# A four-layer graph network on one core: edge features loaded by ScalarE's queue in the typed layer, and 20 blocks of typed rows made during the in-degree count

## The diff under test

Three things change. Staging holds the typed rows alone: the adjacency stage no longer loads edge features, and its staged rows shrink from 192 to 128 floats. In the typed layer every group's edge features are loaded by ScalarE's DMA queue, and SyncE's queue loads only staged typed rows, so that a staged group comes in two transfers. The first 20 blocks of typed rows are made during the in-degree count, spread over its 101 steps, and stored by ScalarE's queue; the other 29 stay in the slot stage. The copy of the edge features in the build waits for the node rows, and is written in pieces of 25 rows.

```diff
@@ -60,7 +60,7 @@
 SPER = 10
 DIRECT = tuple(n * TURN // (TURN - STAGED) for n in range(TURN - STAGED))
 ROWW = D + FE
-SROW = U * ROWW
+SROW = U * D
 EPS = 1e-5
 MIN_NORM = 1e-15
 MAX_NORM = 1.0 - 0.004
@@ -375,6 +375,57 @@
         def along_t(v, n):
             return v.rearrange("p (g t) -> p g t", t=TU).unsqueeze(2).to_broadcast([P, TG, n, TU])
 
+        EARLY = 20
+
+        def turned(act, b, b0):
+
+            act.wait_ge(s_xT, b + 1)
+            if b >= b0 + 2:
+                act.wait_ge(s_m, b - 1)
+            act.copy(xTs[b % 2], ps[2][:, 0:P]).then_inc(s_xTe, 1)
+
+        def relus(act, b, b0):
+
+            act.wait_ge(s_m, b + 1)
+            if b >= b0 + 2:
+                act.wait_ge(s_z, b - 1)
+            for t in range(T):
+                made = act.activation(mTs[b % 2][:, t * P:(t + 1) * P], ps[3][:, t * P:(t + 1) * P], ACT.Relu,
+                                      bias=beT[:, t:t + 1])
+            made.then_inc(s_me, 1)
+
+        def rows_out(act, b):
+
+            act.wait_ge(s_z, b + 1)
+            at_least(act, s_mst[b % MZ], 16 * (b // MZ))
+            act.copy(zrows[b % MZ][:, 0:T * D], ps[4][:, 0:T * D]).then_inc(s_ze, 1)
+            act.copy(zrows[b % MZ][:, T * D:KINDS * D].rearrange("p (k c) -> p k c", k=2),
+                     psum[:, 6 * 512:8 * 512].rearrange("p (k c) -> p k c", k=2)[:, :, 0:T * D]).then_inc(s_ze, 1)
+
+        def turn_x(pe, b, b0):
+
+            if b > b0:
+                pe.wait_ge(s_xTe, b)
+            pe.transpose(ps[2][:, 0:P], X[:, b * D:(b + 1) * D], ident).then_inc(s_xT, 1)
+
+        def messages(pe, b, b0):
+
+            pe.wait_ge(s_xTe, b + 1)
+            if b > b0:
+                pe.wait_ge(s_me, b)
+            for t in range(T):
+                made = pe.matmul(ps[3][:, t * P:(t + 1) * P], weT[:, t * D:(t + 1) * D], xTs[b % 2], start=True, stop=True)
+            made.then_inc(s_m, 1)
+
+        def typed_out(pe, b):
+
+            pe.wait_ge(s_me, b + 1)
+            at_least(pe, s_ze, 2 * b)
+            for t, to in enumerate((ps[4], ps[6], ps[7])):
+                made = pe.matmul(to[:, 0:T * D], mTs[b % 2][:, t * P:(t + 1) * P], wnT[:, (t + 1) * T * D:(t + 2) * T * D],
+                                 start=True, stop=True)
+            made.then_inc(s_z, 1)
+
         in_count = ps[5][:, 0:NB]
         out_count = ps[5][:, 64:64 + NB]
 
@@ -401,7 +452,10 @@
                 sp.dma_start(edge_fields[tail, :].rearrange("(p u) r -> p (u r)", u=U), fillf).then_inc(s_pads, 16)
                 sp.dma_start(edge_feats[tail, :].rearrange("(p u) r -> p (u r)", u=U), fille).then_inc(s_pads, 16)
                 sp.dma_start(by_place[E:BROWS, :], fillf[0:BROWS - E, 0:NF]).then_inc(s_pads, 16)
-                sp.dma_start(edge_feats[FRONT:FRONT + E, :], attr).then_inc(s_feats, 16)
+                sp.wait_ge(s_x, 32)
+                assert E % (2 * 25) == 0
+                sp.dma_start(edge_feats[FRONT:FRONT + E, :].rearrange("(a b r) f -> b a (r f)", a=2, r=25),
+                             attr.rearrange("(a b r) f -> b a (r f)", a=2, r=25)).then_inc(s_feats, 16)
                 spots = marks.rearrange("(p c) o -> p (c o)", p=P)
                 width = MARKS // P
                 for c0 in range(0, width, U * FE):
@@ -459,6 +513,16 @@
                 act.wait_ge(s_wT, T + T * (T + 1) + 2)
                 act.copy(w3ew[:, :], ps[6][0:FE, 0:D]).then_inc(s_wTe, 1)
                 act.wait_ge(s_x, 32)
+                for j in range(EARLY + 2):
+                    if j < EARLY:
+                        turned(act, j, 0)
+                    if 1 <= j < EARLY + 1:
+                        relus(act, j - 1, 0)
+                    if j >= 2:
+                        b = j - 2
+                        rows_out(act, b)
+                        act.wait_ge(s_ze, 2 * b + 2)
+                        act.dma_start(typed_msgs[b * P:(b + 1) * P, :], zrows[b % MZ]).then_inc(s_mst[b % MZ], 16)
 
             @block.tensor
             def _(pe):
@@ -477,17 +541,24 @@
                 pe.wait_ge(s_wTe, T + 4)
 
 
-                def ins(i, more=TB):
-                    for j in range(more):
-                        hist_sum(pe, in_count, i * TB + j, j % 2, opens=isinstance(i, int) and i + j == 0,
-                                 closes=isinstance(i, int) and i * TB + j == HB - 1)
-                in_steps(pe, PAIRS, ins)
-                ins(PAIRS, DST_REST)
+                pe.wait_ge(s_x, 32)
+                done = 0
+                for n in range(HB):
+                    hist_sum(pe, in_count, n, n % 2, opens=n == 0, closes=n == HB - 1)
+                    while done < (n + 1) * (EARLY + 2) // HB:
+                        if done < EARLY:
+                            turn_x(pe, done, 0)
+                        if 1 <= done < EARLY + 1:
+                            messages(pe, done - 1, 0)
+                        if done >= 2:
+                            typed_out(pe, done - 2)
+                        done += 1
 
                 pe.wait_ge(s_tot, 1)
                 pe.matmul(ps[2][:, 0:NB], before[:, :], indeg, start=True, stop=True).then_inc(s_pref, 1)
                 pe.matmul(ps[2][:, 64:64 + NB], ones[:, :], indeg, start=True, stop=True).then_inc(s_pref, 1)
                 pe.wait_ge(s_end, 1)
+                pe.wait_ge(s_ze, 2 * EARLY)
                 pe.transpose(ps[4][0:NB, 0:P], ends, ident).then_inc(s_endT, 1)
                 pe.transpose(ps[4][0:NB, P:2 * P], steps_, ident).then_inc(s_endT, 1)
                 pe.wait_ge(s_past, 1)
@@ -982,8 +1053,8 @@
                 sp.dma_start(same_row[:, 0:CHUNKS].rearrange("o (p j) -> (o p) j", j=JB), same[0:CP, :]).then_inc(s_same_st, 16)
                 sp.dma_start(same_row[:, CHUNKS:OVR], zeros[0:1, :]).then_inc(s_same_st, 16)
                 for n in range(GB):
-                    if 3 <= n < NB + 3:
-                        b = n - 3
+                    b = EARLY + n - 3
+                    if EARLY <= b < NB:
                         sp.wait_ge(s_ze, 2 * b + 2)
                         sp.dma_start(typed_msgs[b * P:(b + 1) * P, :], zrows[b % MZ]).then_inc(s_mst[b % MZ], 16)
                     if n == MARK_LOAD:
@@ -1142,77 +1213,40 @@
                     at_least(act, s_slot_st[k], 16 * (n // 2))
                     act.copy(tabs[:, k, 0:3, :], ps[k][:, 0:3 * SLOTS].rearrange("p (r g) -> p r g", r=3)).then_inc(s_slot_e, 1)
 
...
                 for n in range(GB + 1):
                     if n < GB:
                         pick(n)
                     if n >= 1:
                         store(n - 1)
-                        if n - 1 < NB:
-                            turned(n - 1)
-                    if 2 <= n < NB + 2:
-                        message(n - 2)
-                    if 3 <= n < NB + 3:
-                        rows(n - 3)
+                    b = EARLY + n
+                    if EARLY <= b - 1 < NB:
+                        turned(act, b - 1, EARLY)
+                    if EARLY <= b - 2 < NB:
+                        relus(act, b - 2, EARLY)
+                    if EARLY <= b - 3 < NB:
+                        rows_out(act, b - 3)
 
             @block.tensor
             def _(pe):
                 def outs(j0, j1):
                     for j in range(j0, j1):
                         hist_sum(pe, out_count, HB + j, (HB + j) % 2, opens=j == 0, closes=j == HB - 1)
...
                 outs(0, AHEAD)
                 for n in range(GB):
                     k = n % 2
-                    if n < NB:
-                        turn(n)
+                    b = EARLY + n
+                    if b < NB:
+                        turn_x(pe, b, EARLY)
                     pe.wait_ge(s_sb_st, n + 1)
                     pe.wait_ge(s_slw_st, n + 1)
                     at_least(pe, s_slot_w, n - 1)
                     for r, st in enumerate((sl_st, sb_st, w_st)):
                         last = pe.transpose(ps[k][:, r * SLOTS:(r + 1) * SLOTS], st[:, k * SLOTS:(k + 1) * SLOTS], ident)
                     last.then_inc(s_slot_T, 1)
-                    if 1 <= n < NB + 1:
-                        message(n - 1)
-                    if 2 <= n < NB + 2:
-                        rows(n - 2)
+                    if EARLY <= b - 1 < NB:
+                        messages(pe, b - 1, EARLY)
+                    if EARLY <= b - 2 < NB:
+                        typed_out(pe, b - 2)
                     outs(*shares[n])
 
 
@@ -1307,24 +1340,12 @@
                 sp.dma_start(pairs4[:, g, :, :], edge_pairs[bass.ds(first[g - g0], GE), :]
                              .rearrange("(p u) r -> p u r", u=U)).then_inc(s_pairs_in[h], 16)
 
-        def feats_part(sp, i, h):
-
-            c0, c1 = part(i, h)
-            if c0 == c1:
-                return
-            first = registers(mybir.EngineType.SP, start_staged, i * SPER + c0, c1 - c0, E + FRONT)
-            at_least(sp, s_sst[h], i * 16)
-            for c in range(c0, c1):
```

(56 more changed lines are left out.)

## The program it belongs to

```python
x = layernorm(x + L0(x, W_e, b_e, W_n, b_n, src, dst, edge_type, node_type))
x = layernorm(x + L1(x, weight, bias, (src, dst), edge_weight))     # weighted sum of rows
x = layernorm(x + L2((src, dst), x))                                # degree-normalised sum
x = layernorm(x + L3(x, edge_attr, src, dst, weight, weight_edge, bias))

def L0(x, ...):                                  # the typed layer
    parts = [relu(x)]
    for t in range(3):
        msg = relu(x[src] @ W_e[t].T + b_e[t])
        msg = where(edge_type == t, msg, 0)
        parts.append(segment_sum(msg, dst, N))
    agg = concatenate(parts, axis=1)             # N x 512
    out = where(node_type == t, agg @ W_n[t].T + b_n[t]) for each t
    return out + x

def L3(x, ...):                                  # needs segment_sum(edge_attr @ weight_edge, dst)
    m = edge_attr @ weight_edge + x[src]
    agg = segment_sum(m, dst, N) * clip(deg, 1) ** -0.5
    return relu(agg @ weight + bias)
```

## The kernel as it stood

| | before |
|---|---|
| time, median of 3 | 5,078.31 us (5,077.43 to 5,086.81) |
| the profiled execution's own time | 5,076.16 us |
| its span in the trace | 5,074.3 us |
| mean granted TensorE clock | 0.898 |
| busy: TensorE, VectorE, ScalarE, GpSimd | 74%, 64%, 26%, 39% of the span |
| moved by DMA | 1,297.27 MB, mean 256 GB/s |
| direct and staged loads of edge features | 456 of 128 KB |

### Its profile

How to read it: one execution, slowest core, us unless ns; L and a number is a source line. 1 busy time by engine, 2 the same in 40 slices (tenths; PEclk the granted TensorE clock), 3 DMA queues, 4 the chain that set the end, 5 groups by cost and what they waited for, 6 DMA issues and landing times. The chain is left out here.

```text
span 5074.3 us, 99492 instructions
## 1 busy us (share of the span) xinstructions
PE 3734.5 (74%) x38930; PEld 2726.4 (54%) x38930; DVE 3253.4 (64%) x4529; ACT 1312.4 (26%) x3164; POOL 1981.4 (39%) x2050
## 2 busy tenths in 40 slices
PE   4457755555565565645888886499998699989997
PEld 3345655555555555545777775255555244444444
DVE  7886898888888888875777766666666400230022
ACT  0015666655565555640000002100001100010000
POOL 0051277777777777745777773000000003000300
PEclk6558898989988889888999998799999899989998
DMA  9636789999999999997777785488885467656664
GB/s 310 229 104 223 274 302 341 341 339 342 341 345 334 338 345 343 347 238 237 228 227 228 227 228 123 184 305 305 303 305 202 152 204 227 199 164 202 212 191 140
DMA packets 710811, 1297.27 MB, mean 256 GB/s; under 512 B 367385, under 2 KB 512429, under 8 KB 701261
## 3 DMA queue, kind: packets, MB, share of 16 engines
q1 hardware_dynamic: 579516, 823.86, 50.0%
q10 hardware_dynamic: 60300, 314.88, 16.2%
q0 software_dynamic: 70576, 152.66, 11.7%
HBM read 814.90 MB, written 529.03 MB: 265 GB/s over the span
## 5 line engine op out<-in xcount | busy, mean ns | idle before, releaser
L1460 PE MATMUL psum<-big 128*128 128x98 bf16 x7936 | 928.3, 215 | 694.9 <-DVE big L1441 486.4
L1411 POOL DMA_INDIRECT big<-typed_msgs,big x1216 | 1150.4, 946 | 513.2 <-issue 333.9
L1460 PEld LDWEIGHTS psum<-big 128*128 128x128 bf16 x7936 | 790.4, 100 | 749.9 <-DVE big L1441 521.2
L2111 PE MATMUL psum<-big 128*128 128x512 bf16 (+1 forms) x4704 | 992.6, 374 | 82.4 <-DMA big<-adj 82.4
L1461 PE MATMUL psum<-big 128*128 128x49 bf16 x7936 | 914.2, 197 | 1.8 <-issue 1.6
L1462 PE MATMUL psum<-big 128*128 128x49 bf16 x7936 | 909.8, 190 | 1.3 <-issue 1.2
L1462 PEld LDWEIGHTS psum<-big 128*128 128x128 bf16 x7936 | 839.8, 106 | 3.4 <-issue 3.4
L1461 PEld LDWEIGHTS psum<-big 128*128 128x128 bf16 x7936 | 795.3, 100 | 0.6 <-issue 0.5
L2111 PEld LDWEIGHTS psum<-big 128*128 128x128 bf16 x4704 | 460.5, 98 | 606.0 <-DMA big<-adj 82.9
L1696 PE MATMUL psum<-big 128*128 128x192 f32 x3648 | 647.6, 333 | 122.8 <-DMA big<-typed_msgs,big 110.0
L1921 PE MATMUL psum<-big 128*128 128x416 f32 x1984 | 656.5, 494 | 63.5 <-DVE big L1955 62.4
(11 more groups left out here) (320 smaller groups left out, 2743.3 us busy)
## 6 DMA issues: line engine op xcount, KB each, us to landing
wadj<-big ACTq DMA_DIRECT2D x248, 784.0 KB
big<-wadj SPq DMA_DIRECT2D x124, 1568.0 KB, 7.1
big<-adj SPq DMA_DIRECT2D x210, 896.0 KB, 4.8
big<-staged SPq DMA_DIRECT2D x304, 384.0 KB, 4.1
staged<-big SPq DMA_DIRECT2D x60, 1920.0 KB
adj<-big ACTq DMA_DIRECT2D x62, 1568.0 KB
big<-edge_feats SPq DMA_DIRECT2D x456, 128.0 KB, 4.2
edge_feats<-in_edge_attr SPq DMA_DIRECT2D x1, 51562.5 KB, 165.5
```

The source lines that it names most:

```text
L1411: pool.indirect_dma_start(out=sgot4[:, c, u, 0:D], out_offset=None, in_=typed_rows, in_offset=bass.IndirectOffsetOnAxis(ap=pairs4i[:, g, u ...
L1460: pe.matmul(to[:, 0:2 * NB], lo, hi_b[:, q, t, 0:2, 0:NB], start=True, stop=False)
L2111: last = pe.matmul(ps[c % 2][:, 0:len(blocks) * P], terms_[:, k, b * D:(b + 1) * D], ring_a[:, m % RA, 0:len(blocks), s * P:(s + 1) * P], ...
```

## Forecast, written ahead of the run

Bounds: full DMA engines with late stores in the adjacency stage, GpSimd's gathers in the typed layer. 110 us gained there, 25 lost in the typed layer, 25 lost in the build, 25 back in slots: 4,995 us, 8 in 10 between 4,930 and 5,075.

## On the chip

The edit saved 1.5% of the run time.

| | before | after |
|---|---|---|
| time, median of 8 runs each | 5,082.59 us (5,077.43 to 5,086.93) | 5,003.39 us (4,998.37 to 5,010.37) |
| profiled span | 5,074.3 us | 5,002.3 us |
| mean granted TensorE clock | 0.898 | 0.917 |
| busy: TensorE, VectorE, ScalarE, GpSimd | 74%, 64%, 26%, 39% | 74%, 65%, 26%, 40% |
| moved by DMA | 1,297.27 MB | 1,217.78 MB |

The ratio is 0.9846, 95% interval 0.9835 to 0.9856: 79 us faster. Stage lengths come from one profiled execution of each kernel.

What follows compares the result with a forecast made beforehand.

Steps and rivals of the forecast that it cites:

- The main cause: Adjacency stage: late stores on full DMA engines hold up the loop; taking 79.7 MB away gains 110 us.
- Bytes alone: Adjacency stage: 79.7 MB less in 304 staged groups, 233 us at 342 GB/s; transfers would then need about 1,400 us.
- The floors: Adjacency stage: VectorE 1,457 us and GpSimd 1,486 us for 1,216 gathers stand above the transfers; 1,520 us taken.
- The typed layer: Staged groups cut into 512 and 256 bytes: 456 groups need 807 us of DMA for 784, 25 us lost.
- worst case: Typed layer: small pieces can't pass share 0.85, layer 950 us; with 25 us lost in build and slots, about 5,160 us.
- The step that failed: Typed layer: a direct group costs 1.77 us of DMA if a staged one costs 1.15 us; that price for all.
- The build: In-degree count: typed blocks each hold TensorE up several us, two buffers cover only part; some 25 us lost.
- The slot stage: Slot stage, with fewer typed blocks left in it: gives about 25 us back.

## Review

### Why the prediction was right

**The main cause: the DMA engines of the adjacency stage.** The prediction said that late adjacency stores on full DMA engines held up the loop, and that taking 79.7 MB away there would gain 110 us. Measured from the first loop step to the first typed step: 1,692.6 us before, 1,570.3 us after, 122 us less. In 500 us of the loop ScalarE's wait for its stores fell from 116.2 to 23.5 us, VectorE's wait for TensorE from 55.6 to 4.2 us, and the DMA share from 0.99 to 0.89. With the staging of before put back into the changed kernel (feature loads and wide rows in the adjacency stage, the typed layer's loads as changed) the time rose by 120 us to 5,123.80 us, and the loop from 1,464 to 1,645 us, with ScalarE's wait back at 123.3 us of 500: all of the gain lies there.

**Bytes alone weren't it.** The prediction counted bytes at 342 GB/s: 79.7 MB, 233 us. With the feature loads back in pieces of 1 KB (39.8 MB, half of what the change took away) the loop stayed at 1,459 us, since the engines stood at a share of 0.97 and VectorE still had the longer work. With the same bytes in pieces of 256 bytes, as the kernel before had them, the loop took 1,566 us; with the wider stores as well, 1,645 us. Instructions, order and waits of these loads cost nothing that shows (loads of 4 KB in the same places: 5,001.39 us). By the share, the change freed more than the 233 us: 0.99 of 1,638 us before and 0.89 of 1,464 us after are some 320 us of full engines apart, an estimate from 500 us of each loop. The Trainium skill, page "DMA: Bandwidth & Descriptors", section "Specifications", asks for transfers of at least 512 bytes for line rate. The 107 us between the two runs of equal bytes agree, though no run here tried these loads in pieces of 512 bytes.

**The floors.** The prediction gave VectorE 1,457 us for the loop and GpSimd 1,486 us for 1,216 gathers, and put the stage at 1,520 us. VectorE's loop took 1,464 us and is busy nearly throughout (495.83 of 500 us); the gathers took 1,544 us from first to last. GpSimd's price of 1.22 us a gather was read from a stretch in which it also waited for stores. Back to back it begins one each 1.25 us, 1,520 us for all, and near the end it waited 24.65 us for a staged store. So the change traded one bound for another: the loop became 174 us shorter, of which 52 us went into waiting behind it, where GpSimd was still gathering for 80 us. The 122 us are made up of 94 us by which the gathers took less (1,638 to 1,544 us) and 28 us by which the stretch from the last gather to the typed layer got shorter (53.7 to 25.3 us), for which the prediction had no term. With a quarter of the staged gathers replaced by plain loads the gathers ended before the loop, the gap fell from 106 to 33 us, and the time to 4,972.36 us; the loop grew by 41 us there, so only 31 us came out. These lines of GpSimd show the end of the gathers in the changed kernel (start, us, and in brackets the idle time before):

```profile
2179.16 0.95 POOL L1429 DMA_INDIRECT big<-typed_msgs,big  x1 [0.30 <-issue]
2204.76 0.95 POOL L1429 DMA_INDIRECT big<-typed_msgs,big  x1 [24.65 <-DMA staged<-big]
...
2223.53 0.95 POOL L1429 DMA_INDIRECT big<-typed_msgs,big  x1 [0.30 <-issue]
2235.86 0.95 POOL L1623 DMA_INDIRECT big<-typed_msgs,big  x1 [11.38 <-POOLq L1390]
```

**The typed layer: mechanism right, size too large.** The prediction feared that staged groups cut into pieces of 512 and 256 bytes would fill the engines and cost 25 us, and in its worst case that such pieces couldn't pass a share of 0.85, which would make the layer 950 us long. The share rose from 0.80 to 0.92 over 500 us of the stage, past 0.85 and short of full, and GpSimd's direct gathers stayed the slower side (196 in 254 us in both kernels): 797.7 us before, 800.8 us after. The step that failed took a group in small pieces at 1.77 us of DMA, what a share of 0.79 leaves for a direct group if a staged one costs 1.15 us; the share of 0.92 over 1.72 us a group is 1.58 us.

**The build: mis-sized.** The prediction gave 25 us for twenty blocks of typed rows in the in-degree count, since TensorE had room there and two buffers would cover part. It cost 60 us: 225.5 us grew to 285.2 us, and VectorE waited 57.8 us for TensorE where it had waited none. With all typed rows in the slot stage the build was back at 225.5 us and the time at 4,956.43 us. Room on average didn't help. These are the windows of the count before and after (us, busy of TensorE, its weight loads, VectorE, ScalarE, GpSimd, clock, DMA share, GB/s):

```profile
42.00:240.00 198.00, 102.14 (x1632) 84.36 (x1632) 190.43 (x247) 0.14 (x1) 0.00 (x0) 0.50 0.78 257
42.00:300.00 258.00, 183.12 (x1892) 142.83 (x1892) 193.03 (x246) 46.76 (x120) 0.00 (x0) 0.72 0.68 248
```

TensorE got 81 us more to do, four a block, and the stage grew by 60: the two buffers, filled 1.6 us apart, hid about one us a block, and VectorE waited out the other three, twenty times. The products were longer than in the slot stage, too: one of 384 columns took 663 ns in this count, 506 ns in the slot stage before, and the granted clock was 0.78 and 0.85 in windows of the two. Before, TensorE had run the count at 0.50, the lower of its levels, and was busy for half of it. How much of the 60 us is the clock's was not tried.

**The slot stage gave back less.** Expected were 25 us, measured 15 us (18 us between the changed kernel and the one with no early rows). In its table steps TensorE's busy time fell from 218.07 to 177.29 us and ScalarE's from 169.59 to 128.31 us, but VectorE's only from 196.37 to 191.93 us, and VectorE's busy time and waits make up all but 7 us of these steps in both kernels. Its waits, before (in all, times, longest, us):

```profile
DVE big L1097 <- ACT big L1143: 43.2, 18, 19.4
DVE big L358 <- PE psum L366: 19.9, 30, 2.4
```

and after:

```profile
DVE big L1168 <- ACT big L1214: 40.5, 12, 18.5
DVE big L358 <- PE psum L366: 11.8, 17, 2.2
```

63.1 us became 52.3 us: the larger wait, for ScalarE, hardly moved.

**The sum.** Forecast were -110 us for the adjacency stage, +25 us for the typed layer, +25 us for the build and -25 us for the slot stage; measured -122 (loop and gap together), +3, +60 and -15 us. The time of 5,003 us lay 8 us beside the forecast in part by luck: the build and the slot stage came out 45 us worse, the adjacency stage and the typed layer 34 us better. The prediction's worst case did count 25 us lost in build and slots together, where its forecast counted none. One part of the change is a loss: without the early typed rows the rest gains 47 us more.

**Open.** Towards the end of the adjacency stage transfers slow down in the kernel before, in the changed one and in the one with fewer gathers: 216 GB/s at a share of 0.92 between 2,201 and 2,244 us before, 172 GB/s at 0.98 between 2,144 and 2,187 us after. The traces say which transfers these are: the packets of GpSimd's gathers. After the change 12,799 of them took 18.4% of the 16 engines' time between 1,000 and 1,500 us, 0.12 us each; between 2,140 and 2,230 us 1,660 took 58.4%, 0.51 us each (before: 0.10 us, and 0.47 us between 2,201 and 2,271 us). Why they slow down stays open. The 206,250 edges need at most 452 of the 456 groups, so the last groups are filler, whose edges all name row 0; whether gathers of one and the same row are slow, and whether this lengthened the loop with fewer gathers, was not tried.

### What to carry to other kernels

Where DMA engines are full, count pieces as well as bytes, and look for the engine that stands next: here VectorE and GpSimd lay 11% and 6% under the old 1,638 us, and they took the rest of the gain. Work moved into an engine's idle share can cost its bursts rather than its average if the partner has only two buffers. Here four us of work a block cost three us of waiting; leaving the blocks where they were was 47 us faster, and bursts divided into pieces that the buffers cover were not tried. A change of several parts is worth timing part by part: one of them lost 47 us here under a net gain.

### What the runs showed of the hardware

- 39.8 MB in pieces of 256 bytes instead of 1 KB, at equal bytes, lengthened a loop on nearly full engines from 1,459 to 1,566 us.
- In the typed layer the same bytes at the same 228 GB/s took a DMA share of 0.80 as whole staged rows and 0.92 as pieces of 512 and 256 bytes, at 3 us of 798.
- A share of 0.97 at 346 GB/s held nothing up that shows: ScalarE's wait for stores was 30.3 us in 500 us there, against 116.2 us at 0.99 and 341 GB/s in the kernel before.
- At the end of the adjacency stage a packet of a gather took 0.51 us of its DMA engine, against 0.12 us in the middle of it.
